# Expert-choice top-k by counting the scores ahead of each own token, with the expert sum made as experts end

### What does this kernel compute?

```python
x = x + tanh(g_xattn[0]) * xattn0(layernorm(x), ctx)       # 16 heads, 1500 context rows
# feed-forward 0
S = sigmoid(xt @ Wg).T                     # 8 experts x 896 tokens
G, I = top_k(S, 224)                       # ties go to the earlier token
hid = gelu(einsum('ekh,ehf->ekf', xt[I], W1) + b1)
out = (einsum('ekf,efh->ekh', hid, W2) + b2) * G[..., None]
x = x + tanh(g_ffn[0]) * zeros_like(xt).at[I].add(out)
x = x + tanh(g_xattn[1]) * xattn1(layernorm(x), ctx, mask) # 16 heads of 8
x = x + tanh(g_ffn[1]) * moe1(layernorm(x))                # top 2 of 8 experts per token
```

### What was edited?

The threshold search goes. Each of the 16 copies (lanes) of an expert takes 7 of the core's 112 own tokens. For each of its 7 tokens a lane counts, in one pass over all 896 scores, the scores greater than the token's own; a token with fewer than 224 ahead of it is taken. Ties are put in order in advance: GpSimd adds one unit in the last place to the scores of tokens that come earlier in the reference's order, for the batches of other cores by a flag of each batch (two steps, the first inside the attention loop at tile 76), for the own tokens of lower lanes by a comparison with the column; equal scores inside one lane are counted apart. The gates of the tokens lie in the lane that owns them, and the spreading matmul sums over the lanes of an expert.

On TensorE the key/value items 6 to 11 and the two halves of the gate spread stand between the experts; ScalarE evicts items 4 to 11 one after each expert. The first four expert outputs are gated and added together, the others one by one. One mask copy goes from ScalarE to VectorE, and the two mean and variance results of the next norm have other banks.

```diff
+            link(pool.tensor_copy(columns[:, :], columns_i[:, :]))
+            link(pool.tensor_copy(expert[:, :], block1[:, :].rearrange("p (e j) -> p e j", j=LANES)[:, :, 0]))
+            pool.sem_inc(sem("lane_consts"), 1)
+
+            def move_foreign(i):
+
+                c0, n = GROUPS[i]
+                pool.wait_ge(sem("ld_first"), 16)
+                pool.wait_ge(sem("sig"), PIECES * (i + 1))
+                v = sig[:, c0:c0 + n].bitcast(I32).rearrange("p (b q) -> p b q", q=NQ)
+                first = foreign_first[:, c0 // NQ:(c0 + n) // NQ].unsqueeze(2).broadcast_to([P, n // NQ, NQ])
+                pool.tensor_tensor(v, v, first, ALU.add).then_inc(sem("sig_moved"), 1)
...
+                if g == MOVE_AT:
+                    move_foreign(0)
...
+            move_foreign(1)
             for m in range(12):
+                if m == OWN_MOVE:
+
+                    pool.wait_ge(sem("mine"), 1)
+                    v = sig[:, OWN0:].bitcast(I32)
+                    pool.tensor_tensor(v, v, below[:, :], ALU.add).then_inc(sem("sig_moved"), 1)
...
-            def count_digits(r):
-                pe.wait_ge(sem("tk_flag"), r + 1)
-                pe.matmul(bank(SIDE, 1), block1[:, :], flag[:, :], start=True, stop=True).then_inc(sem("tk_sum"), 1)
-
             def up0(e):
                 if e >= 2:
                     pe.wait_ge(sem("f0_h"), e - 1)
@@ -872,34 +893,39 @@
                                      hid[:, e % 2, OWN * f:OWN * (f + 1)], start=f == 0, stop=f == FF0 // P - 1)
                 last.then_inc(sem("f0_y"), 1)
-            def spread_gates(L):
-                pe.wait_ge(sem(f"g{L}"), 1)
+            def spread_token_gates(h):
+                pe.wait_ge(sem("token_gates"), 1)
+                if h:
+                    pe.wait_ge(sem("y_gated"), 1)
+                for e in range(4 * h, 4 * h + 4):
+                    last = pe.matmul(bank(SIDE)[:, OWN * (e % 4):OWN * (e % 4 + 1)], expert[:, e:e + 1].broadcast_to([P, P]),
+                                     tmp[:, 0:OWN], start=True, stop=True)
+                last.then_inc(sem("gates_spread"), 1)
...
             up0(0)
             up0(1)
-            for r in range(E):
-                count_digits(r)
-                if r:
-                    down0(r - 1)
-                    if r + 1 < E:
-                        up0(r + 1)
-            down0(E - 1)
-            for m in range(6, 9):
-                key_or_value(m)
+            for e in range(E):
+                down0(e)
+                if e + 2 < E:
+                    up0(e + 2)
+                if e < 6:
+                    key_or_value(6 + e)
+                if e == 4:
+                    spread_token_gates(0)
+                if e == 6:
+                    spread_token_gates(1)
             pe.wait_ge(sem("f0_out"), E)
-            spread_gates(0)
-            for m in range(9, 12):
-                key_or_value(m)
-            pe.wait_ge(sem("kv_f"), 12)
             pe.wait_ge(sem("repk"), 1)
-            pe.matmul(bank(1, OWN), ones_b[0:KS_ROWS, :], repk[:, :], start=True, stop=True).then_inc(sem("keep_mm"), 1)
...
-            copy_mask((1, 1))
...
-                if e in (1, 2):
+                if e:
                     key_or_value(3 + e)
                 if e:
                     act.wait_ge(sem("f0_y"), e)
                     act.activation(y_e[:, e - 1, :], bank(Y0[(e - 1) % 2], OWN), ACT.Identity,
                                    bias=small[:, B2 + e - 1:B2 + e]).then_inc(sem("f0_out"), 1)
-            for m in range(6, 12):
-                key_or_value(m)
...
+            def lane_constants():
+
+                dve.wait_ge(sem("lane_consts"), 1)
+                link(dve.tensor_scalar(lane[:, :], lane[:, :], LANES - 1, None, ALU.bitwise_and))
+                link(dve.tensor_copy(lane_c[:, 0:1], lane[:, :]))
+                link(dve.tensor_scalar(lane_c[:, 1:2], lane_c[:, 0:1], float(EACH), None, ALU.mult))
+                dve.tensor_scalar(own_lane[:, :], columns[:, 0:LANES], lane_c[:, 0:1], None, ALU.is_equal)
+                dve.tensor_scalar(below[:, :], columns[:, :], lane_c[:, 1:2], None, ALU.is_lt).then_inc(sem("below"), 1)
...
+            copy_mask((1, 1))
             group("sigmoid", OWN_GROUP, 0, 1)
             dve.wait_ge(sem("sig"), 2 * PIECES + 1)
-
-            for r in range(E):
-                now = (jsh[:, 0:1] if r == 0 else cand[:, :]).bitcast(F32)
-                link(dve.tensor_scalar(tmp, sig, now, 0.0, ALU.is_ge, ALU.add, accum_out=reach[:, 0:1]))
-                dve.tensor_scalar(flag[:, :], reach[:, 0:1], float(TOPK), unit_c[:, r:r + 1], ALU.is_ge, ALU.mult
-                                  ).then_inc(sem("tk_flag"), 1)
-                if r + 1 < E:
-                    dve.tensor_tensor(stem[:, :], prefix[:, :], jsh[:, r + 1:r + 2], ALU.bitwise_or)
-
-                dve.wait_ge(sem("tk_sum"), r + 1)
-                link(dve.tensor_scalar(digit_i[:, :], bank(SIDE, 1), -float(2 ** SHIFTS[r]), None, ALU.add))
-                if r + 1 < E:
-                    dve.tensor_tensor(cand[:, :], stem[:, :], digit_i[:, :], ALU.bitwise_or)
-                link(dve.tensor_tensor(prefix[:, :], prefix[:, :], digit_i[:, :], ALU.bitwise_or))
-
-            thr = prefix[:, :].bitcast(F32)
-
-            sig_own = sig[:, OWN0:]
-            sel, eq, rank, ones_own = (tmp[:, OWN * k:OWN * (k + 1)] for k in range(4))
-            dve.wait_ge(sem("ld_earlier"), 16)
-            above = mark(dve.tensor_scalar(tmp, sig, thr, 0.0, ALU.is_gt, ALU.add, accum_out=reach[:, 1:2]))
-            tied_before = mark(dve.scalar_tensor_tensor(earlier, sig, thr, earlier, ALU.is_equal, ALU.mult, accum_out=tied[:, 1:2]))
-            dve.wait_ge(sem("dve_chain"), above)
-            dve.memset(ones_own, 1.0)
-            dve.tensor_scalar(sel, sig_own, thr, None, ALU.is_gt)
-            equal = mark(dve.tensor_scalar(eq, sig_own, thr, None, ALU.is_equal))
-            places = mark(dve.tensor_scalar(tied[:, 0:1], reach[:, 1:2], -1.0, float(TOPK), ALU.mult, ALU.add))
-            dve.wait_ge(sem("dve_chain"), equal)
-            dve.tensor_tensor_scan(rank, eq, ones_own, 0.0, ALU.add, ALU.mult)
-            dve.wait_ge(sem("dve_chain"), max(tied_before, places))
-            link(dve.tensor_tensor(tied[:, 2:3], tied[:, 0:1], tied[:, 1:2], ALU.subtract))
-            link(dve.scalar_tensor_tensor(eq, rank, tied[:, 2:3], eq, ALU.is_le, ALU.mult))
-            link(dve.tensor_tensor(sel, sel, eq, ALU.add))
-            dve.tensor_tensor(sel, sel, sig_own, ALU.mult).then_inc(sem("g0"), 1)
+            by_lane = lambda v: v.rearrange("p (j i) -> p j i", i=EACH)
+            link(dve.tensor_tensor(by_lane(picked[:, 0:OWN]), by_lane(sig[:, OWN0:]),
+                                   own_lane[:, :].unsqueeze(2).broadcast_to([P, LANES, EACH]), ALU.mult))
+            dve.tensor_reduce(mine[:, :], picked[:, 0:OWN].rearrange("p (j i) -> p i j", i=EACH), AX, ALU.add
+                              ).then_inc(sem("mine"), 1)
+            dve.wait_ge(sem("mine"), 1)
+            link(dve.tensor_tensor(same[:, :, :], mine[:, :].unsqueeze(1).broadcast_to([P, EACH, EACH]),
+                                   mine[:, :].unsqueeze(2).broadcast_to([P, EACH, EACH]), ALU.is_equal))
+            link(dve.tensor_tensor(same[:, :, :], same[:, :, :], tril[:, 0:EACH, 0:EACH], ALU.mult))
+            link(dve.tensor_reduce(lane_gates[:, :], same[:, :, :], AX, ALU.add))
+            dve.wait_ge(sem("sig_moved"), 3)
+            counted = []
+            for i in range(EACH):
+                if i >= 2:
+                    dve.wait_ge(sem("dve_chain"), counted[i - 2])
+                counted.append(mark(dve.tensor_scalar((tmp, picked)[i % 2], sig, mine[:, i:i + 1], 0.0, ALU.is_gt, ALU.add,
+                                                      accum_out=ahead[:, i:i + 1])))
+            dve.wait_ge(sem("dve_chain"), counted[-1])
+            link(dve.tensor_tensor(ahead[:, 0:EACH], ahead[:, 0:EACH], lane_gates[:, :], ALU.add))
+            link(dve.scalar_tensor_tensor(lane_gates[:, :], ahead[:, 0:EACH], float(TOPK), mine[:, :], ALU.is_lt, ALU.mult))
+            dve.tensor_tensor(by_lane(tmp[:, 0:OWN]), own_lane[:, :].unsqueeze(2).broadcast_to([P, LANES, EACH]),
+                              lane_gates[:, :].unsqueeze(1).broadcast_to([P, LANES, EACH]), ALU.mult).then_inc(sem("token_gates"), 1)
             xo = hid[:, 1, 0:OWN]
-            dve.wait_ge(sem("f0_out"), E)
-            for h in range(2):
-                dve.wait_ge(sem("gb0"), h + 1)
-                y = y_e[:, 4 * h:4 * h + 4, :].rearrange("p e n -> p (e n)")
-                last = dve.tensor_tensor(y, y, bank(6 + h, 4 * OWN), ALU.mult)
-            link(last)
-            link(dve.tensor_reduce(xo, y_e[:, :, :].rearrange("p e n -> p n e"), AX, ALU.add))
-            dve.scalar_tensor_tensor(x_own, xo, gates[:, 2:3], x_own, ALU.mult, ALU.add).then_inc(sem("x_own"), 1)
```

(94 more changed lines are left out.)

7 lines of the change are left out of this document (removed).

### Where does the old version spend its time?

The page is one execution under the profiler, slowest core; times in us unless marked ns, Lnnn a source line. Parts: engine busy times, 40 slices in busy tenths (PEclk is TensorE's granted clock), DMA queues, the critical chain, the costliest instruction groups (busy, mean ns, idle before and its releaser), DMA issues.

```text
span 703.0 us, 16919 instructions; the slowest of 8 cores (690.6 to 703.0 us)
## 1 busy us (share of the span) xinstructions
PE 646.2 (92%) x6787; PEld 485.3 (69%) x6787; DVE 457.4 (65%) x893; ACT 477.7 (68%) x642; POOL 506.7 (72%) x336
## 2 busy tenths in 40 slices
PE   5899999999899999989998899998999778599977
PEld 4457776677677687676765677776776758477876
DVE  5687665666656656546779556465678668699743
ACT  3697777777677657766876677576768686555541
POOL 6489888989788787886888699697887232358700
PEclk9999999999999999999999999999999999789988
DMA  8689999999999999999999999999999933600000
GB/s 246 168 161 171 237 220 197 246 219 238 179 213 232 212 231 187 216 220 211 215 247 194 234 249 248 196 235 203 228 216 222 195 121 72 200 19 1 2 1 4
DMA packets 370349, 128.43 MB, mean 183 GB/s; under 512 B 354416, under 2 KB 360672, under 8 KB 369888
## 3 DMA queue, kind: packets, MB, share of 16 engines
q1 hardware_dynamic: 358176, 105.59, 81.8%
q10 hardware_dynamic: 12096, 21.77, 12.3%
HBM read 36.82 MB, written 0.11 MB: 53 GB/s over the span
## 4 chain that ended last, share of the span: by engine, by line
PE 26%; DMA 23%; POOL 23%; issue 12%; DVE 7%; SPq 5%; ACT 3%; POOLq 0%; DVEq 0%; ACTq 0%
DMA W<-work 10%; POOL work L548 8%; DMA W<-third_probabilities 7%; POOL W L548 6%; POOL third_probabilities L548 6%; PE ps L733 5%; DMA W<-W 5%; PE ps L940 3%; SPq L400 3%; PE ps L592 2%; POOL context_rows_low L514 2%; PE ps L594 2%; PE ps L593 2%; PE ps L918 2%; PE ps L979 2%
## 5 line engine op out<-in xcount | busy, mean ns | idle before, releaser
L1426 DVE TENSOR_REDUCE tile_score_maxima<-ps 128x1 f32<-128x1500 f32 x112 | 192.5, 1719 | 145.2 <-PE ps L594 145.2
L733 PE MATMUL ps<-context_rows,W 128*128 128x128 bf16 (+1 forms) x2688 | 251.8, 220 | 12.7 <-DMA W<-W 5.3
L733 PEld LDWEIGHTS ps<-context_rows,W 128*128 128x128 bf16 (+1 forms) x2688 | 210.8, 96 | 22.8 <-DMA W<-W 6.1
L733 PE MATMUL ps<-context_rows_low,W 128*128 128x128 bf16 x1344 | 165.2, 218 | 0.0
L1091 ACT ACTIVATE work<-ps,minus_maxima 128x1500 f32<-128x1500 f32 x75 | 113.3, 1511 | 63.6 <-DVE minus_maxima L1433 63.6
L548 POOL TENSOR_TENSOR work<-work 128x1500 bf16<-128x1500 f32 x38 | 116.2, 3059 | 35.2 <-ACT work L1101 19.5
L548 POOL TENSOR_TENSOR third_probabilities<-third_probabilities 128x1500 bf16<-128x1500 f32 x37 | 112.4, 3039 | 36.9 <-ACT third_probabilities L1101 27.2
L733 PEld LDWEIGHTS ps<-context_rows_low,W 128*128 128x128 bf16 x1344 | 130.2, 97 | 5.8 <-issue 1.4
L592 PE MATMUL ps<-context_T,queries_outputs 128*128 128x500 bf16 x336 | 128.5, 382 | 1.8 <-DVE rcol L1486 1.6
L594 PE MATMUL ps<-context_T,queries_outputs 128*128 128x500 bf16 x336 | 128.5, 382 | 0.0
L548 POOL TENSOR_TENSOR W<-work,x_rows 128x1500 bf16<-128x1500 f32 x37 | 112.7, 3047 | 20.1 <-DMA W<-W 12.8
(11 more groups left out here) (286 smaller groups left out, 966.9 us busy)
## 6 DMA issues: line engine op xcount, KB each, us to landing
context_rows<-in_ctx_rows ACTq DMA_DIRECT2D x42, 256.0 KB, 4.3
context_T<-in_ctx_T ACTq DMA_DIRECT2D x42, 250.0 KB, 4.3
W<-in_W SPq DMA_DIRECT2D x3, 768.0 KB, 5.5
M_N_split<-in_V SPq DMA_DIRECT2D x1, 2048.0 KB, 7.5
context_rows<-in_ctx_rows SPq DMA_DIRECT2D x6, 256.0 KB, 9.1
context_T<-in_ctx_T SPq DMA_DIRECT2D x6, 250.0 KB, 8.1
queries_outputs<-M_N_split SPq DMA_DIRECT2D x32, 46.9 KB, 2.1
W<-in_W SPq DMA_DIRECT2D x5, 256.0 KB, 4.3
```

What stands on the lines that cost most here:

```text
L733: last = pe.matmul(outputs_of(tau), v[0:n, a, c, :], cx_part(b % 2, low, slice(C * c, C * (c + 1)))[0:n], start=a + c + low == 0, stop=a = ...
L1426: dve.tensor_reduce(m_raw[:, tau % 4:tau % 4 + 1], scores_of(tau), mybir.AxisListType.XY, ALU.max, negate=True).then_inc(sem("m_raw"), 1)
```

### How long did it take before?

| what | value |
|---|---|
| median of 3 runs | 700.17 us |
| profiled execution, its own time | 705.11 us |
| its span on the slowest core, 6 (all cores 690.6 to 703.0) | 703.0 us |
| granted clock of TensorE, mean of each core | 0.970 to 0.975 |
| busy of the span: PE / DVE / ACT / POOL | 92% / 65% / 68% / 72% |
| 575 to 590 us on core 6: busy PE / DVE / ACT / POOL | 13.49 / 11.76 / 9.78 / 2.27 us, clock 0.89 |
| 590 to 600 us on core 6 | 8.73 / 7.91 / 5.91 / 3.42 us, clock 1.00 |
| 600 to 615 us on core 6 | 7.67 / 9.56 / 8.60 / 5.04 us, clock 0.66 |
| the mask copy of ScalarE at 570.80, of VectorE at 570.00 | 1.45, 0.54 us |
| issues of layer-1 key rows, 16 tiles, core 6 | 572.3 to 604.6 us |

### What was predicted before the run?

VectorE's search was taken to bound the layer-0 feed-forward, and the experts after the change. 700.2 - 6.5 (x_own earlier) + 0.3 (GpSimd add in the attention loop) = 694.0 us, range 691.0 to 698.0.

### Did it help?

Change in run time: -0.47%.

In the first comparison the changed kernel took 695.51 us (median of 20 runs) and the kernel before 699.15 us (20 runs): a ratio of 0.9953 with a 95% interval of 0.9932 to 0.9974, so 3.3 us less, 0.5%. The forecast was 6.2 us less. Ratios and mean spans in this document leave out the executions, of either kernel, that are in the chip's slower state or over 1.5% above the fastest one, while the medians take in all of them.

A forecast was written before the change was run, and what follows sets the result against it.

The forecast's parts named there:

- What bounds the stage: Layer-0 feed-forward: VectorE's search sets the end; with seven independent counts gates are ready near 583, then the experts set it.
- The experts' pace: Layer-0 experts: 2.7 us each with a key/value item between, ending near 593 as before; x_own 6.5 us earlier.
- What comes behind: After x_own: everything is a chain and should move along; layer-1 key rows, about 2 us a tile, keep their lead.
- I give back 0.3 us: Attention loop: one added GpSimd add over 448 columns, about 1 us, partly on the chain, costs 0.3 us.
- sentence on what could go most wrong: Attention loop: small buffers shift the third probability buffer, its DMAs or the add slow tiles; 704 us; slower given 0.05.

### Why was the prediction right in the stage and twice too large in the sum?

**What bounds the stage: right.** The prediction said that VectorE's search set the end of the layer-0 feed-forward, that with seven independent counts in its place the gates would be ready at about 583 on its clock (16.3 us after the own residual, the last addition ahead of the top-k, had ended at 566.7), and that the experts would then set the end. Measured are gates at 15.2 us after the residual, and 5.81 us in which VectorE waits for TensorE. One turn it left out: in the kernel before the gates came late for more than x_own, the residual stream behind the experts. The last three key/value items (pieces of layer 1's keys and values) stood behind the gates' matmuls on TensorE, and ScalarE copied them until 602.04, 0.6 us after x_own was written at 601.44. It was these copies that the norm behind waited for. ScalarE and TensorE of the kernel before, core 6:

```profile
601.40 0.64 ACT L1170 ACTIVATE work<-ps 125x512 f32<-125x512 f32 x1
...
602.09 0.22 PE L902 MATMUL ps<-repeat_keep,ones_bf 107*128 107x112 bf16 x1 [1.72 <-ACT work L1170]
```

**The experts' pace: right in the time, in part by luck.** It forecast 2.7 us for an expert with a key/value item in between, an end of the experts as before, and x_own 6.5 us earlier. Measured are 2.53 us, an end 0.8 us earlier (26.1 against 26.9 us after the residual), and x_own 6.5 us earlier (28.6 against 35.1). But the forecast has no term for the clock. In 24 core traces of the kernel before (and of its builds with the add alone or the buffer moved) TensorE had the lower clock for 3.4 us or more of this stage, and where it was 3.4 us, x_own came at 34.2 to 34.8 us. With the changed stage, items between the experts, most cores had next to none, and x_own came at 28.6; where it was 3.4 to 3.8 us, x_own came at 29.5 to 29.6. By these rows an estimate is that at equal time at the lower clock the new order wins about 4.9 us, and that some 1.6 of the 6.5 us come from the clock that stays up; no run holds the clock fixed. With the six items put back behind the experts x_own came 5.3 us earlier still: the items, and not the counting, hold it up. About 0.9 us of that are two additions of VectorE, which take 0.52 to 0.54 and 0.87 to 0.88 us instead of 0.27 while GpSimd multiplies key/value rows. That order also brought the norm's output 1.2 us forward and the last instruction 0.8 us (128.2 against 129.0 us after the residual, median of the cores of one trace; the seven traces with the items between the experts have 128.9 to 129.8), so putting them between costs a little rather than nothing.

**What comes behind: nearly right.** It took the rest for a chain that moves along. The norm was another 0.8 us shorter: in the kernel before, TensorE had the norm's mean ready 1.2 us after x_own, as it waited for the last key/value copy; in the changed one 0.6 us after it on six of the eight cores. About 0.4 us went again in the attention of layer 1. In all the cores are 5.9 to 7.2 us shorter behind the loop, 6.9 between the medians, against 6.5 forecast.

**The term that failed: "I give back 0.3 us" for the attention loop.** About 3 us went there, close to half of the gain: the stage wins 6.6 us in the mean of all traces, the mean core only 3.4 to 4.1. The term stood for the GpSimd add of 448 columns at tile 76, and what was lost is not that add's. It takes 0.93 us and is on the chain of six cores, yet the kernel before with only such an add took 0.9988 of its time (interval 0.9955 to 1.002), and the changed kernel with the add at tile 98, on no core's chain, stayed at 0.9958. What the sum put at nothing is the new place of the third probability buffer.

**The main cause of the measured outcome** is therefore a gain of 5.9 to 7.2 us on each core behind the loop, because the gates no longer wait for eight rounds of search, less about 3 us that the change lost in the loop through where its new small buffers put another one. They moved the third probability buffer, so that the rows that its DMAs transpose no longer begin at a multiple of 128 bytes. With 64 bytes of padding in front of it and no other edit (the mask rows behind it move along), the kernel took 0.9911 of the time before (0.9877 to 0.9945) and its mean core was 6.9 us shorter; with 192 bytes 0.9898 (0.9854 to 0.9943), mean core 5.6 us shorter. With 128 bytes, which keep the odd multiple of 64, it stayed at 0.9948 (0.9915 to 0.9981), mean core 4.0 us shorter. Other edits of the changed kernel that left the buffer where it was gave 0.9958 and 0.9954. About 2 us of it are lost behind the weight loads of tiles 70 to 74, where transposing DMAs stand on the chain: from tile 76 to 80 the changed kernel needs 18.6 and 18.8 us in the two good placements, 19.5 to 21.8 in the others, with single cores up to 25.8.

The prediction's sentence on what could go most wrong named this mechanism (small buffers shift the third probability buffer and slow its DMAs), but put it at 704 us, 10 us above its sum and so three times too dear, and had nothing for it in the sum.

**What stays open.** How much the placement costs is known only roughly. Moving the buffer alone in the kernel before cost 1.7 us in the mean core (0.6 to 2.9) and nothing in the ratio that its interval can tell from zero (1.0012, 0.9981 to 1.0043). In the changed kernel the build with 192 bytes of padding is 1.7 us (0.8 to 2.4) shorter than that with 128, and the one with 64 bytes is 3.4 us (2.3 to 4.5) shorter than one without. Whether the change's other parts add to the cost isn't shown. How the placement acts is only half shown too. The DMA that is late most clearly isn't one of the moved buffer: it is the second transpose of tile 75, which reads `work`, behind the third buffer's transposes of tile 74 and a weight load. From its issue to its last packet it takes 5.9 to 7.1 us (mean of eight cores) in the six traces of the changed kernel with the buffer at an odd multiple of 64 bytes, and 5.1 to 5.4 us in the five others, the kernel before with its buffer moved among them. In the traces the 256-byte packets that transpose the third buffer's rows between tiles 75 and 88 take 19.0 to 22.1 ns in the mean where the rows start at a multiple of 256 bytes (three traces) and 22.2 to 24.9 ns elsewhere (eight traces). The Trainium skill, page "DMA: Bandwidth & Descriptors", section "How a descriptor splits into AXI transactions", says that a transaction has to begin at a 256-byte-aligned address; by that a descriptor of 256 bytes that begins elsewhere needs two transactions instead of one. The packet times agree with it in that they are longer off the boundary. The kernel's time does not quite: with 192 bytes of padding the rows start at 128 modulo 256, the packets are as long as in the bad placements (22.5 ns), and the kernel has most of the gain all the same. There the measurement decides: a remainder of 128 is not shown to cost time, though its mean core won 5.6 us where a remainder of 0 won 6.9, on another chip.

### What carries over to other kernels?

A change that adds or drops a small buffer moves every larger one behind it. Where DMAs read such a buffer in a loop that is short of DMA time, print the addresses before and after, and pad so that the rows they read start at a multiple of 256 bytes, as they did before; here 64 bytes of padding about doubled the gain.

When a kernel's slowest of eight cores scatters by more than the change is worth, compare stages core by core, from one event to another: the stage gave 6.9 us with a spread of about 1 us between cores, while the whole kernel hid that half of it was lost somewhere else. Compare the granted clock of the stage too: an order of work that keeps TensorE fed wins that back as well.

### What did the runs show of the hardware that was not expected?

- An operation's time on one trace's chain is not its price. A GpSimd operation of 0.93 us was on the chain of six cores of the changed kernel; put alone into the kernel before it was on the chain of three, for 0.14 to 0.43 us, and the mean core changed by 0.1 us (with an interval of about 1 us either way).
- The loop's tile times repeat to 0.1 us on all eight cores for tens of tiles. What differs between cores and executions are a few steps that wait for transposing DMAs; from tile 76 to 80 the same program needs 17.7 to 24.1 us on the cores of one execution.
- VectorE's add over 112 columns takes 0.27 us in most of its calls; of the five that the changed kernel makes in its expert sum, two take 0.52 to 0.54 and 0.87 to 0.88 us, on all eight cores. Both run into a GpSimd multiplication of key/value rows and end 0.13 us behind it. Products of VectorE with one operand in PSUM, at the same time, keep their 0.27 us, and with the items behind the experts, where no GpSimd operation overlaps, all five adds take 0.27 to 0.28 us. Core 0 of the changed kernel, DVE and POOL:

```profile
581.71 0.52 DVE L1578 TENSOR_TENSOR x_rows<-x_rows 128x112 f32<-128x112 f32 x1
...
582.57 0.88 DVE L1578 TENSOR_TENSOR x_rows<-x_rows 128x112 f32<-128x112 f32 x1
...
580.95 2.37 POOL L601 TENSOR_TENSOR context_rows<-work,context_rows 125x512 bf16<-125x512 f32 x2 [2.27 <-ACT work L1195]
```

- TensorE's pace in this stage hangs on what it did just before. In the kernel before it was busy for 0.43 of 2.20 us when the search began (core 0), and then had the lower clock for 6.8 us; with the counting in place of the search it was busy for 2.08 of 2.50 us there, and the clock stayed up. Eight matmuls of an up product take 1.71 us at 1.2 GHz and 0.89 us at 2.4 GHz (kernel before, core 6).
